# Spreading the first batch's moments and normalisation over two steps of a fused attention kernel, and moving a sum of squares on TensorE

**Profiler page.** One profiled execution on the slowest core, in us unless ns is written; L12 is line 12 of the kernel. 1 busy time (PEld: TensorE's weight loads), 2 busy tenths in 40 slices (PEclk: granted clock), 3 DMA queues, 4 the chain that ended last, 5 costly groups with the idle time before them and its releaser, 6 DMA issues.

```text
span 1490.0 us, 23928 instructions
## 1 busy us (share of the span) xinstructions
PE 1442.1 (97%) x8058; PEld 1227.7 (82%) x8058; DVE 1107.0 (74%) x2098; ACT 977.1 (66%) x2223; POOL 861.2 (58%) x702
## 2 busy tenths in 40 slices
PE   7899899999999999999999999999999999999997
PEld 5678788888887888888888888888888887878885
DVE  7877777777777777777777777777777776787776
ACT  6865466666766667676676767667676675666563
POOL 4775355555554466666675757566576754654431
PEclk9999899999999999999999999999999999999999
DMA  8410011111111333334343433443434331321002
GB/s 318 155 65 1 29 44 43 43 49 45 43 56 45 117 116 134 131 129 150 104 142 128 136 131 115 136 139 115 137 118 144 115 123 33 103 71 36 8 1 85
DMA packets 55497, 142.76 MB, mean 96 GB/s; under 512 B 5393, under 2 KB 5393, under 8 KB 55377
## 3 DMA queue, kind: packets, MB, share of 16 engines
q1 hardware_dynamic: 51616, 128.90, 25.2%
q0 software_dynamic: 3760, 12.32, 2.9%
HBM read 126.79 MB, written 14.42 MB: 95 GB/s over the span
## 4 chain that ended last, share of the span: by engine, by line
PE 85%; DVE 5%; POOL 5%; issue 2%; ACT 2%; DMA 0%; POOLq 0%; SPq 0%; ACTq 0%; DVEq 0%
PE j_bank L471 11%; PE j_bank L473 11%; PE j_bank L472 11%; PE w_bank L471 10%; PE w_bank L473 9%; PE w_bank L472 9%; PE t_bank L525 7%; PE s_bank L471 4%; PE s_bank L473 4%; PE s_bank L472 4%; PE t_bank L492 2%; PE t_bank L590 1%; PE t_bank L591 1%; PE w_bank L621 1%; POOL xnT_raw L1589 1%
## 5 line engine op out<-in xcount | busy, mean ns | idle before, releaser
L806 ACT ACTIVATE prob<-s_bank,neg_bias,q_scale 128x512 f32<-128x512 f32 x256 | 198.5, 776 | 206.7 <-DVE neg_bias L1233 206.7
L1076 DVE TENSOR_TENSOR probT_lo<-t_bank,probT_hi 128x512 fp32r<-128x512 f32 x264 | 179.1, 689 | 181.4 <-ACT probT_hi L767 181.3
L1282 DVE SCALAR_TENSOR_TENSOR x_sb<-w_bank,inv_sum,x_sb 128x512 f32<-128x512 f32 x256 | 190.0, 743 | 0.9 <-PE w_bank L473 0.9
L1212 DVE TENSOR_REDUCE neg_max<-s_bank 128x1 f32<-128x512 f32 x256 | 169.2, 682 | 0.0
L1529 POOL TENSOR_TENSOR xnT_lo<-xnT_raw,xnT_hi 128x512 fp32r<-128x512 f32 (+2 forms) x47 | 126.3, 2689 | 60.6 <-ACT xnT_hi L767 60.6
L525 PE MATMUL t_bank<-ident,prob 128*128 128x128 f32 x1024 | 154.2, 273 | 7.0 <-ACT prob L806 4.9
L1569 POOL TENSOR_TENSOR q_scale<-q_ss,minus_half 128x4 f32<-128x4 f32 x64 | 65.8, 1028 | 155.1 <-DVE q_ss L1225 155.1
L767 ACT CAST probT_hi<-t_bank 128x512 fp32r<-128x512 f32 x264 | 152.1, 589 | 3.8 <-PE t_bank L483 2.1
L471 PE MATMUL j_bank<-wkv_lo,cT_hi 128*128 128x256 f32 x512 | 145.9, 285 | 3.2 <-DVE oT_lo L1076 3.2
L525 PEld LDWEIGHTS t_bank<-ident,prob 128*128 128x128 f32 x1024 | 122.9, 140 | 28.0 <-ACT prob L806 6.4
L473 PE MATMUL j_bank<-wkv_hi,cT_lo 128*128 128x256 f32 x512 | 145.6, 284 | 0.0
(11 more groups left out here) (266 smaller groups left out, 4437.7 us busy)
## 6 DMA issues: line engine op xcount, KB each, us to landing
stage<-w SPq DMA_DIRECT2D x96, 256.0 KB, 2.9
xnT_raw<-w_gu SPq DMA_DIRECT2D x31, 704.0 KB, 4.1
cT_raw<-w_gu SPq DMA_DIRECT2D x31, 704.0 KB, 4.6
xnT_raw<-w_dn SPq DMA_DIRECT2D x16, 768.0 KB, 4.3
cT_raw<-w_dn SPq DMA_DIRECT2D x15, 768.0 KB, 4.8
planes<-bits SPq DMA_DIRECT2D x16, 512.0 KB, 4.2
y<-stage SPq DMA_DIRECT2D x31, 256.0 KB, 3.9
x_sb<-x SPq DMA_DIRECT2D x5, 1024.0 KB, 8.3
```

What stands on the lines that cost most here:

```text
L806: nc.scalar.activation(prob[:, i, :], s_bank[i % 2][:], ACT.Exp, bias=neg_bias[:, u % 2, i:i + 1], scale=q_scale[:, u % 2, i:i + 1], accum ...
L1076: return nc.vector.tensor_tensor(dst, src, hi, ALU.subtract)
L1212: nc.vector.tensor_reduce(neg_max[:, u % 2, i:i + 1], s_bank[i % 2][:], AX_X, ALU.max, negate=True).then_inc(own_max, 1)
L1282: nc.vector.scalar_tensor_tensor(out=here, in0=w_bank[0 if packed else i % 2][:], scalar=inv_sum[:, w % 2, i:i + 1], in1=here, op0=ALU.mul ...
```

**Starting point.**

| | before |
|---|---|
| median of 3 runs | 1491.29 us (1490.92 to 1491.99) |
| the profiled execution: its time, its span | 1491.8 us, 1490.0 us |
| TensorE matmuls busy | 1442.1 us, 97% of the span |
| VectorE (DVE) busy | 1107.0 us, 74% |
| ScalarE (ACT) busy | 977.1 us, 66% |
| GpSimd (POOL) busy | 861.2 us, 58% |
| chain of waits that ended last: TensorE, VectorE, GpSimd, issue | 85%, 5%, 5%, 2% |
| granted TensorE clock, mean | 0.992 |

**Computes.**

```
x = x + tanh(g_xattn[0]) * attention0(layernorm(x), ctx)
x = x + tanh(g_ffn[0])   * bit_weights(layernorm(x))
# third: 16 heads; q and k are rms-normalised, so each needs a sum of squares
q = rmsnorm(heads(layernorm(x) @ Wq), gq);  k = rmsnorm(heads(ctx @ Wk), gk);  v = heads(ctx @ Wv)
x = x + tanh(g_xattn[1]) * (softmax(q @ k.T / sqrt(128)) @ v) @ Wo
# fourth: each token goes to 4 of 16 experts
m, var = mean(x), var(x);  rows = (x - m) / sqrt(var + 1e-5)
x = x + tanh(g_ffn[1]) * sum_over_4(weight * (silu(rows @ gate[e]) * (rows @ up[e])) @ down[e])
```

**Modification.** Statistics and aggregation of batch 0 leave the front of step 18 and are placed singly between VectorE's other instructions of the step; the inverse deviation on GpSimd moves to the end of step 18; two of the four normalisations of step 19 and a memset move behind the low half of the values. On TensorE the two matmuls of the queries' sum of squares stand behind the turn of the gathered rows only where `down` is true, so in step 20 alone they now stand in front of it.

```diff
--- before.py
+++ after.py
@@ -670,11 +670,11 @@
 
                 scores(0)
                 scores(1)
-                if not packed:
+                if not down:
                     query_squares()
                 turn_rows()
                 project_down()
-                if packed:
+                if down:
                     query_squares()
                 values()
                 key_value(0)
@@ -1339,6 +1339,11 @@
                     dve.wait_ge(h_hi, b + 1)
                     lower(hT[1], w_bank[1][:, 0:HW], f32(hT[0])).then_inc(h_lo, 1)
 
+                def normalised(i):
+                    here = x_sb[:, 0, i, :]
+                    nc.vector.tensor_scalar(here, here, mean_var[:, 0, i, 0:1], rstd[:, 0, i:i + 1],
+                                            ALU.subtract, ALU.mult).then_inc(rows_ready, 1)
+
                 def take(k):
                     if not 0 <= combine < NT:
                         return
@@ -1383,19 +1388,19 @@
                     block_experts()
                 if t == T0 - 2:
                     dve.wait_ge(w_added, 4 * (LAST[0] + 1))
-                    batch_moments(0, NMOMENTS)
+                    statistics(0, 0, NMOMENTS)
                 if t == T0 - 1:
                     dve.wait_ge(x0_out, 16)
                     dve.wait_ge(rstd_ready, NMOMENTS // NT + 1)
-                    for i in range(NT):
-                        here = x_sb[:, 0, i, :]
-                        nc.vector.tensor_scalar(here, here, mean_var[:, 0, i, 0:1], rstd[:, 0, i:i + 1],
-                                                ALU.subtract, ALU.mult).then_inc(rows_ready, 1)
-                    nc.vector.memset(h_row[:, I:], 0.0).then_inc(pad_ready, 1)
+                    normalised(0)
+                    normalised(1)
                 take(0)
                 take(1)
                 if not packed:
                     values_lo()
+                if t == T0 - 1:
+                    normalised(2)
+                    normalised(3)
                 if deferred(t - 1):
                     add_before(3)
                 if packed:
@@ -1421,6 +1426,10 @@
                     probs_lo(0)
                     maximum(2)
                     shift(2)
+                    if t == T0 - 2:
+                        statistics(0, 1, NMOMENTS + 1)
+                    if t == T0 - 1:
+                        nc.vector.memset(h_row[:, I:], 0.0).then_inc(pad_ready, 1)
                     take(2)
                     values_rows()
                     if t == 0:
@@ -1431,6 +1440,11 @@
                     if t == 1:
                         spot(2)
                         spot(3)
+                    if t == T0 - 2:
+                        statistics(0, 2, NMOMENTS + 2)
+                        statistics(0, 3, NMOMENTS + 3)
+                        for i in range(NT):
+                            mean_variance(0, i, NMOMENTS + i)
                     take(3)
                     probs_lo(1)
                     probs_lo(2)
@@ -1634,8 +1648,6 @@
                 if up:
                     take_rows(b + 1)
                 query_scale()
-                if t == T0 - 2:
-                    inverse_deviations(NMOMENTS // NT, 0)
                 if fresh(w):
                     lower_wo(w)
                 if t and fresh(t):
@@ -1653,6 +1665,8 @@
                     take_rows(0)
                 down_lo()
                 squares_lo()
+                if t == T0 - 2:
+                    inverse_deviations(NMOMENTS // NT, 0)
 
             for kind, b in POOL_ORDER:
                 if kind == "H":
```

**Predicted.** TensorE, busy 97% of the span, was taken to set the end, so only its holes around steps 18 to 20 count: 1.3 + 0.55 + 0.4 = 2.3 us takes 1491.3 to 1489.0 us, range 1487.8 to 1490.5.

**After the run.** Run time stayed within half a per cent, down by 0.21%.

| | before | after |
|---|---|---|
| median | 1491.29 us (9 runs, 1490.06 to 1492.07) | 1487.40 us (9 runs, 1486.32 to 1489.81) |
| ratio | | 0.9979 (95% interval 0.9971 to 0.9988) |
| the profiled execution: its time, its span | 1491.8 us, 1490.0 us | 1488.45 us, 1486.7 us |
| matmuls busy | 1442.1 us | 1441.2 us |
| granted TensorE clock, mean | 0.992 | 0.991 |

The kernel is faster by 0.21%, or 3.1 us by the ratio and 3.9 us by the medians. The interval, 0.12 to 0.29%, does not settle on which side of 0.2% it lies. The median lies 0.4 us under the low end of the range that was forecast.

A forecast was written before the change was run, and what follows sets the result against it.

The forecast's parts named there:

- Step 18: Step 18: with one statistics instruction in front, oT_lo comes sooner and nearly all of TensorE's 1.53 us wait goes; net 1.3 us.
- 0.1 on top for the output weights: Step 18: the moved inverse deviation lets the low half of the output weights come sooner, gaining about 0.1 us.
- 0.3 given back: Step 18: 2.2 us of statistics and aggregations exceed VectorE's 1.41 us idle by 0.8, costing TensorE an estimated 0.3.
- Step 19: Step 19: two of four normalisations leave the front, so the 0.55 us wait for oT_lo goes whole.
- the rows, written later in their step, would hold nobody: Step 19: rows reach memory about 0.7 us later, but their gather is issued far behind, so nothing waits.
- Step 20: Step 20: squares matmuls fill about 0.5 us of the 1.09 us wait before row turns; probability turns may wait 0.1; net 0.4.
- The way to the slower side: Step 18: oT_lo held by its high half, 0.8 us excess VectorE work delays splits and scores, giving 1492.1; slower, chance 0.03.
- faster by over 0.2%: Whole kernel: gain above 3.0 us, needing nearly every hole of the 3.2 us closed and nothing given back; chance 0.18.

**Why the prediction held in the main, and which terms were off.**

**The cause of the gain.** In step 18 VectorE did four statistics and four aggregations in one block. TensorE waited 1.53 us for the split of the attention values (oT_lo) behind it, and then for the low half of the output weights (wo_lo) on GpSimd, which stood behind the inverse deviation made from the same aggregations. With the statistics spread over the step and the inverse deviation moved to its end, and nothing else changed, the stretch that holds all changed instructions (from step 18 to step 22) is 1.56 us shorter. Splitting the normalisations of step 19 alone gains 0.75 us there, putting the two squares matmuls of step 20 first alone 0.06. The whole change gains 2.41 us in that stretch, where 2.3 had been forecast. Nothing of it is lost in the 42 steps behind: the profiled execution leads by 3.14 us at step 22 and by 3.13 at the last step, 0.73 of it older than the stretch.

**Step 18, forecast 1.3 us, measured 1.55** from the squares product of this step to that of the next on TensorE. The prediction took 1.53 us for the wait for oT_lo, 0.1 on top for the output weights and 0.3 given back. The start of the output projection moved 1.70 us forward, and 0.15 were lost again before the third output projection, where the last probability turn waited for the delayed split. So the size came near, but the two terms are not a large one and a small one beside it. In both kernels the output projection started 0.10 us behind the end of wo_lo (479.15 before, 476.73 after), which came 1.71 us sooner in its step. Had wo_lo stayed where it was, an earlier oT_lo could not have moved the projection; with only GpSimd's inverse deviation moved, wo_lo was just as early, but the product behind oT_lo held and the projection came 0.48 us sooner. So neither move alone gives what both give. The statistics moved with the inverse deviation left in place were not run; that half is read from the timelines.

**Step 19, forecast 0.55 us, measured 0.75.** The mechanism, two of four normalisations in front of oT_lo instead of four, was right and the size was read wrongly. The idle time in brackets (0.55) counts from the end of the last matmul, and back to back the next one starts before that end (a matmul is shown as 0.40 us long and the next starts after 0.23). From start to start the hole was 0.95 us (494.39 to 495.34) where 0.23 is usual, so it cost 0.72. The same holds for the hole in step 18: 1.53 in brackets, 1.70 by starts. That the rows, written later in their step, would hold nobody was right: the row turns of step 20 still waited for VectorE's last accumulation alone.

**Step 20, forecast 0.4 us, measured 0.06.** This step of the sum failed. The prediction let the two squares matmuls fill 0.5 us of the wait before the row turns and only 0.1 come back at the first probability turn. They did fill 0.6 us, and the values product started 0.54 us sooner behind the row turns. But the probability turn needs the first softmax, which needs the sum of squares on VectorE; that sum still stood behind the low halves of the gate weights and of the rows, and the softmax started no sooner against the row turns (5.90 us behind them before, 5.91 after). The turn had only 0.2 us of slack over the softmax, and a hole of 0.26 us opened in front of it; the rest went in small pieces, 0.09 between the values products and 0.1 behind the turn. With the whole change and VectorE's sum of squares taken first as well, the hole went and 0.25 us were gained on top.

**The way to the slower side** did not come about: it took oT_lo to be held by its high half on ScalarE. In the kernel after, oT_lo does wait for it, but 0.34 us only, which leaves TensorE 0.1 us of waiting.

**The whole time.** Forecast 1489.0 us; the median came at 1487.4, under the low end of 1487.8, and the chance given to "faster by over 0.2%" was only 0.18. The change explains 2.4 us, the ratio says 3.1 (1.8 to 4.3 by its interval), the medians 3.9. The change's own worth, forecast 2.3 and measured 2.41, agrees more closely than its terms do: steps 18 and 19 gave 0.45 us more than forecast and step 20 0.34 less, and that these cancel is luck.

What the whole time has beyond 2.4 us is not traced to the change. In the profiled execution 0.73 us of the lead arose before any changed instruction ran. All seven changed kernels, one profiled execution each, were ahead of the kernel before in the first step, by 0.4 to 3.2 us; one that only moved a memset was ahead by 0.48. Whether that is chance, or the program's layout has a part in it, stays open. Chance is large enough: 33 runs of the kernel before span 5.2 us (1487.32 to 1492.48). These times go with the mean clock granted to TensorE: with 0.991 and 0.992, 25 of them average 1491.66 us, and three at 0.995 took 1487.3 to 1487.7. Of the nine runs after, four had 0.991 (mean 1489.05, against 1491.36 for before at 0.991: 2.3 us less) and five 0.993 or 0.994 (1486.3 to 1487.4). But this sorts the runs only roughly: at 0.994 the difference is about 3 us (two runs before, four after), and four runs at 0.991 with only step 18 changed average 1491.44, no less than before. Why five of nine had the higher clock here, beside 8 of 33 before, stays open; in the kernel where only a memset was moved, it was two of eleven. The range of the prediction counted the holes and left out this scatter.

The Trainium skill, page "Perfetto Trace Analysis", section "Optimization Strategy", says to look for the gaps on the engine that matters and for the semaphore that ends each. The trace agrees for the 1.53 us gap, which was named by what ended it (oT_lo) and could be closed. The output weights' gap of 0.34 us was labelled "issue" and was found only by the end of the GpSimd instruction, 0.1 us before the matmul.

**What to carry to other kernels.**

A hole on the bounding engine closes when work is moved out of the queue in front of what it waits for; price it from start to start, not by the idle bracket, and look what else from the same source waits right behind it, since one move may gain nothing without the other. Filling a wait by bringing other work forward pays only as far as the next instruction that waits for an unchanged chain: look for the slack there first. For a change of 0.2%, compare inside the traces the starts of one instruction that recurs in every step, since the time outside the changed stretch scatters by more.

**What was not expected of the hardware.**

The start of this kernel is not the same twice, and the largest difference seen goes with the granted clock. This is the busy time by stretch of the kernel before (stretch, length, busy us of each engine and its instructions, then the granted clock, DMA share and GB/s):

```profile
60.00:100.00 40.00, 34.34 (x164) 28.27 (x162) 34.25 (x63) 30.98 (x52) 28.79 (x28) 0.91 0.37 131
...
170.00:180.00 10.00, 5.78 (x20) 4.81 (x20) 7.99 (x19) 1.59 (x4) 3.50 (x3) 0.66 0.10 26
180.00:190.00 10.00, 8.84 (x42) 7.25 (x42) 6.62 (x14) 7.45 (x22) 3.85 (x4) 0.83 0.07 26
```

and of the profiled execution of the kernel that, on top of the change, takes VectorE's sum of squares first in step 20, and whose program is the same there:

```profile
60.00:100.00 40.00, 35.62 (x180) 27.89 (x179) 35.63 (x66) 31.56 (x53) 31.66 (x29) 1.00 0.38 133
...
170.00:180.00 10.00, 7.10 (x37) 6.11 (x37) 7.11 (x17) 3.12 (x7) 3.09 (x3) 0.83 0.11 26
180.00:190.00 10.00, 9.19 (x58) 7.54 (x57) 7.22 (x13) 7.59 (x21) 6.33 (x7) 1.00 0.11 26
```

A clock of 0.91 or 0.66 over a stretch is a part of it at 1.2 GHz and the rest at 2.4. From 60 to 100 us TensorE was busy 34 to 36 of 40 us in both, with holes, and one execution kept the full clock while the other did not. In the fifth step, at 243 to 248 us, the second execution was 4.5 us ahead. Smaller differences are not told by this view: the kernel after has 0.91 and 0.66 in the first two of these stretches as well, and was 0.85 us ahead of before in its first step. The Trainium skill, page "TensorE: Matmul & The Clock Gate", section "What's actually happening", says that the number of slow matmuls at a kernel's start differs between runs of one kernel. No run here counts them; the differences shown here arise later, between 60 and 190 us. In the stretch of the change (450 to 560 us) the granted clock was 1.00 before and after, so none of the 2.41 us is the clock's.
